# One record table that every chunk scatters into, in place of two that alternate

### What does this kernel compute?

```python
h = jnp.maximum(_layernorm(x, axis=-1), 0.0)
x = x + gat(h, edge_index, W_w, W_b, a)          # softmax over the edges of a source node, sum of alpha * Wh[dst]
h = jnp.maximum(_layernorm(x, axis=-1), 0.0)
deg = jnp.zeros((R, N)).at[edge_type, dst].add(1.0)
h_all = jnp.einsum('nd,rdo->rno', h, W_r)
msg = h_all[edge_type, src] / deg[edge_type, dst][:, None]
x = x + jax.ops.segment_sum(msg, dst, num_segments=N) + h @ W0_w.T + W0_b
```

### What was edited?

There is one table for each of the two sorts. A chunk waits for the landing of all scatters ahead of it, a stage buffer is free by the same single count, half as many rows are zeroed, and half as many are loaded behind the sort, where the addition of the two tables is gone. The scratch tiles of that stage lie behind the loaded records and no longer over them.

```diff
-        records = [[nc.dram_tensor(f"records{s}_{i}", [GRANS + JL * P, 2 * GRAN], F32, kind="Internal").ap()
-                    for i in range(2)] for s in range(SORTS)]
+        records = [nc.dram_tensor(f"records{s}", [GRANS + JL * P, 2 * GRAN], F32, kind="Internal").ap() for s in range(SORTS)]
...
-                        for i in range(2):
-                            rows = records[s][i].rearrange("(g r) w -> g (r w)", r=GPG)
-                            for g in range(0, GROUPS + JL * P // GPG, P):
-                                m = min(P, GROUPS + JL * P // GPG - g)
-                                sp.dma_start(rows[g:g + m, :], zero[0:m, :]).then_inc(zeroed, 16)
+                        rows = records[s].rearrange("(g r) w -> g (r w)", r=GPG)
+                        for g in range(0, GROUPS + JL * P // GPG, P):
+                            m = min(P, GROUPS + JL * P // GPG - g)
+                            sp.dma_start(rows[g:g + m, :], zero[0:m, :]).then_inc(zeroed, 16)
...
-                            if n >= 2:
-                                g.wait_ge(scattered[n % 2], 16 * JL * (n // 2))
+                            if n >= 1:
+                                g.wait_ge(scattered, 16 * JL * n)
                             for j in range(JL):
-                                g.indirect_dma_start(records[s][n % 2], bass.IndirectOffsetOnAxis(ap=dest[s][:, n % CHUNKS, j:j + 1], axis=0),
-                                                     stage[i % STAGES][:, c, j, :], None, compute_op=ALU.add).then_inc(scattered[n % 2], 16)
+                                g.indirect_dma_start(records[s], bass.IndirectOffsetOnAxis(ap=dest[s][:, n % CHUNKS, j:j + 1], axis=0),
+                                                     stage[i % STAGES][:, c, j, :], None, compute_op=ALU.add).then_inc(scattered, 16)
...
                         if i >= STAGES:
-                            for m in range(2):
-                                act.wait_ge(scattered[m], 16 * JL * CPB // 2 * (i - STAGES + 1))
+                            act.wait_ge(scattered, 16 * JL * CPB * (i - STAGES + 1))
...
-        rec_in = [carve([SQ, 2 * GROUP]) for _ in range(2)]
+        rec_in = carve([SQ, 2 * GROUP])
...
-        lay = Carve()
+        lay = Carve(carve.at)
...
-                        for i in range(2):
-                            rows = records[s][i][0:GRANS, :].rearrange("(g r) w -> g (r w)", r=GPG)
-                            sp.dma_start(rec_in[i][0:m, n, :], rows[q * P:q * P + m, :]).then_inc(rec_ld, 16)
+                        rows = records[s][0:GRANS, :].rearrange("(g r) w -> g (r w)", r=GPG)
+                        sp.dma_start(rec_in[0:m, n, :], rows[q * P:q * P + m, :]).then_inc(rec_ld, 16)
...
-                    v.wait_ge(rec_ld, 32 * len(blocks))
+                    v.wait_ge(rec_ld, 16 * len(blocks))
...
-                        v.tensor_tensor(rec_in[0][0:m, i, :], rec_in[0][0:m, i, :], rec_in[1][0:m, i, :], ALU.add).then_inc(rec_sum, 1)
-                        v.wait_ge(rec_sum, i + 1)
-                        both = rec_in[0][0:m, i, :].rearrange("g (r f w) -> g f r w", f=2, w=GRAN)
+                        both = rec_in[0:m, i, :].rearrange("g (r f w) -> g f r w", f=2, w=GRAN)
```

More of the change, by code:

```diff
@@ L264, in build @@
                  "values", "lo_hots", "compact", "staged"))
-            scattered = [sem(f"scattered{i}") for i in range(2)]
+            scattered = sem("scattered")
             ALLB = SORTS * BATCHES
-            ZEROS = 16 * SORTS * 2 * -(-(GROUPS + JL * P // GPG) // P)
+            ZEROS = 16 * SORTS * -(-(GROUPS + JL * P // GPG) // P)
             def batch_columns(i):
@@ L340, in _ @@
                             n = i * CPB + c
-                            if n >= 2:
-                                g.wait_ge(scattered[n % 2], 16 * JL * (n // 2))
+                            if n >= 1:
+                                g.wait_ge(scattered, 16 * JL * n)
                             for j in range(JL):
-                                g.indirect_dma_start(records[s][n % 2], bass.IndirectOffsetOnAxis(ap=dest[s][:, n % CHUNKS, j:j + 1], axis=0),
-                                                     stage[i % STAGES][:, c, j, :], None, compute_op=ALU.add).then_inc(scattered[n % 2], 16)
-                    for i in range(2):
-                        g.wait_ge(scattered[i], 16 * JL * ALLB * CPB // 2)
+                                g.indirect_dma_start(records[s], bass.IndirectOffsetOnAxis(ap=dest[s][:, n % CHUNKS, j:j + 1], axis=0),
+                                                     stage[i % STAGES][:, c, j, :], None, compute_op=ALU.add).then_inc(scattered, 16)
+                    g.wait_ge(scattered, 16 * JL * ALLB * CPB)
                 @block.scalar
@@ L762, in build @@
         rel_i = lay([GROUPS * SUB], I32)
-        assert lay.at <= SQ * 2 * GROUP * 2
         with ExitStack() as ps:
             pV = [psum(ps, f"pV{i}", [P, SUB, P]) for i in range(2)]
-            rec_ld, rec_sum, rec_ready, rec_ps, rec_mv, p3 = sem("rec_ld"), sem("rec_sum"), sem("rec_ready"), sem("rec_ps"), sem("rec_mv"), sem("p3")
+            rec_ld, rec_ready, rec_ps, rec_mv, p3 = sem("rec_ld"), sem("rec_ready"), sem("rec_ps"), sem("rec_mv"), sem("p3")
             blocks = [(s, q) for s in range(SORTS) for q in range(QG)]
```

### Where does the old version spend its time?

The page is one execution under the profiler, slowest core; times in us unless marked ns, Lnnn a source line. Parts: engine busy times, 40 slices in busy tenths (PEclk is TensorE's granted clock), DMA queues, the critical chain, the costliest instruction groups (busy, mean ns, idle before and its releaser), DMA issues. The chain is left out here.

```text
span 4757.5 us, 86560 instructions
## 1 busy us (share of the span) xinstructions
PE 3932.9 (83%) x23728; PEld 3131.7 (66%) x23729; DVE 2776.3 (58%) x7470; ACT 1368.1 (29%) x4239; POOL 2769.7 (58%) x2633
## 2 busy tenths in 40 slices
PE   3488887399999999999729999998877877777776
PEld 1366666399999999999714444445666666666654
DVE  8565665587787787787574444444444444444442
ACT  0222322165565565565402111111111111111110
POOL 0066667377777777777302222223777777777773
PEclk8677766599899899998859999998787777777776
DMA  4112112244444444436732332233433333333368
GB/s 129 30 15 17 17 16 14 79 101 102 101 102 102 100 101 101 101 100 89 83 91 124 130 134 123 123 139 113 101 99 101 97 100 99 100 99 100 99 88 114
DMA packets 188775, 436.94 MB, mean 92 GB/s; under 512 B 81340, under 2 KB 111252, under 8 KB 182420
## 3 DMA queue, kind: packets, MB, share of 16 engines
q0 software_dynamic: 132864, 286.77, 29.8%
q1 hardware_dynamic: 55828, 149.09, 8.3%
HBM read 311.98 MB, written 123.72 MB: 92 GB/s over the span
## 5 line engine op out<-in xcount | busy, mean ns | idle before, releaser
L878 POOL DMA_INDIRECT arena<-wh_table,idx_ring x1072 | 1084.8, 1012 | 403.9 <-issue 314.5
L1297 POOL DMA_INDIRECT arena<-rel_table,idx_ring x1072 | 1085.2, 1012 | 335.8 <-issue 314.0
L1345 PE MATMUL rA<-arena 128*128 128x256 f32 x2144 | 764.3, 519 | 326.5 <-issue 195.4
L1345 PEld LDWEIGHTS rA<-arena 128*128 128x128 f32 x2144 | 532.2, 260 | 436.8 <-issue 282.9
L1252 PE MATMUL qH<-arena,hT 128*128 128x512 f32 x1568 | 688.0, 596 | 0.0
L344 POOL DMA_INDIRECT records<-arena,dest x208 | 421.5, 2027 | 421.9 <-ACT arena L388 353.8
L896 ACT ACTIVATE arena<-arena,expo 128x128 f32<-128x128 bf16 x2144 | 652.4, 390 | 6.2 <-DVE expo L1023 6.2
L956 PE MATMUL pA<-arena 128*128 128x129 f32 x4288 | 608.2, 301 | 0.9 <-ACT arena L896 0.9
L1116 POOL TENSOR_TENSOR inv_deg<-inv_deg,arena 128x16 f32 x268 | 176.0, 657 | 726.6 <-ACT arena L1219 577.8
L1392 DVE TENSOR_TENSOR X<-X,rA 128x256 f32 x268 | 112.8, 421 | 784.0 <-PE rA L1345 782.6
L956 PEld LDWEIGHTS pA<-arena 128*128 128x128 f32 x4288 | 562.6, 212 | 1.1 <-ACT arena L896 1.1
(11 more groups left out here) (224 smaller groups left out, 5517.3 us busy)
## 6 DMA issues: line engine op xcount, KB each, us to landing
rel_table<-arena SPq DMA_DIRECT2D x49, 2048.0 KB, 6.3
arena<-wh_table,idx_ring POOLq DMA_INDIRECT x1072
arena<-rel_table,idx_ring POOLq DMA_INDIRECT x1072
wh_table<-proj SPq DMA_DIRECT2D x49, 130.0 KB, 1.9
arena<-wh_table SPq DMA_DIRECT2D x49, 130.0 KB, 2.0
X<-in_x SPq DMA_DIRECT2D x1, 6144.0 KB
out<-X SPq DMA_DIRECT2D x1, 6144.0 KB
arena<-steps_dram SPq DMA_DIRECT2D x2, 2600.0 KB, 15.1
```

The lines of the kernel that those rows point to most:

```text
L878: g.indirect_dma_start(G[sl][:, c, :], None, wh_table, bass.IndirectOffsetOnAxis(ap=idx_ring[sl][:, c:c + 1], axis=0)).then_inc(got[sl], 16)
L1297: g.indirect_dma_start(G1[sl][:, c, :], None, rel_table, bass.IndirectOffsetOnAxis(ap=idx_ring[sl][:, c:c + 1], axis=0)).then_inc(got1[sl] ...
L1345: last = pe.matmul(qA[sl][:, 0:DIM], W1[sl][:, c, :], G1[k.slot(RING)][:, c, :], start=(c == 0), stop=(c == SUB - 1))
```

### How fast was the old version?

| what | value |
|---|---|
| median of 3 runs | 4761.63 us |
| the profiled execution | 4759.16 us |
| its span | 4757.5 us |
| busy share PE / DVE / ACT / POOL | 83% / 58% / 29% / 58% |
| mean granted TensorE clock of the span | 0.824 |
| scatters, L344: count, busy | 208, 421.5 us |
| scatters: first and last start | 227.8, 844.2 us |

### What was expected?

The end of GpSimd's scatter chain in the sort was taken to set the path. 28 us of unabsorbed waits less 14 us saved behind the sort made it 14 us slower, about 4775 us, range 4757 to 4806 us.

### What happened to the run time?

Change in run time: +0.61%.

| | before | after |
|---|---|---|
| median of 9 runs | 4760.14 us | 4783.80 us |
| lowest, highest | 4746.84, 4764.61 us | 4773.47, 4822.11 us |
| the profiled execution, its span | 4759.16, 4757.5 us | 4783.80, 4782.0 us |
| scatters: first and last start | 227.8, 844.2 us | 220.0, 884.9 us |
| first work on loaded records | 868.9 us | 902.2 us |

The kernel became slower: the ratio is 1.0061, with a 95% interval from 1.0035 to 1.0087. The medians lie 23.7 us apart.

The account below looks back on a forecast made before the run.

Parts of the forecast that it names:

- the slack: GpSimd's waits for staged batches in the sort: about 134 us absorb most of 156 us, leaving 25 to 35, say 28.
- the start of the sort: Zeroing ahead of the first scatter at 227.8 us: done long before, so halving it gives nothing.
- The price of a wait: GpSimd's scatters in the sort: waiting for the neighbour's landing costs about 1.5 us for each of 104 chunks, 156 us.
- landings count from the start of the instruction: Scatters on GpSimd: a landing comes 3.1 us behind the scatter's start, so the next chunk starts about 3.4 us behind.
- The floor that the prediction gave for the tail alone: Behind the last batch, staged at 813.6 us: 17 scatters (8.5 chunks) follow back to back, at least 13 us more.
- Behind the sort: Loads with half the bytes save about 7 us; six vanished additions on VectorE's chain save 7 us.
- The way to the other side: GpSimd's slack absorbs all but an 11 us tail, the wake-up is free, 14 us saved behind win: 4758 us.
- the wake-up: GpSimd's restart after a landing: 3.1 us plus wake-up, say 3.4 us; if free, 1.25 us a chunk.

### Why was the prediction right, and where its terms missed?

The prediction said slower by about 14 us, 4775 us, in a range from 4757 to 4806 us. The kernel became slower by 23.7 us, 4783.8 us. The direction and the mechanism hold. The term for the slack was mis-sized by 20 us and the start of the sort, put at nothing, gave 8 us back; that the two partly cancelled is luck.

**The main cause.** With one table, GpSimd must wait for the landing of each chunk's scatters before it issues the next chunk's. With the new waits alone, on one count and with both tables, both loads and the addition kept, the kernel took 4794.87 us against 4761.17 us, 34 us more (ratio 1.0086, interval 1.0054 to 1.0118). With the storage alone (one of the two tables zeroed and loaded, no addition, the old waits) it took 4750.20 against 4761.26 us, 11 us less (ratio 0.9981, interval 0.9967 to 0.9995). That kernel leaves out half of the records, so its total is rough; in its trace 13.7 us were saved up to the first gather. 34 less 11 is 23, beside the 23.7 us of the change; the intervals, 26 to 56 us and 2 to 16 us, are wider than that agreement. It is the wait and not the shared table: landings have a median of 3.1 us with one table and 3.1 to 3.2 us with two.

**The price of a wait**, said to be 1.5 us for each of 104 chunks, 156 us: right. The trace has 98 waits for a landing with 184.3 us in place of 0.30 us each, 155 us more, 1.58 us a wait. That landings count from the start of the instruction also held: the usual next start is 1.55 + 1.7 = 3.25 us behind the last one.

**The slack**, said to be 134 us, with 25 to 35 us left over, 28 in the sum: this is the step that failed in size. GpSimd's waits for staged batches fell from 128.4 to 16.0 us, and its gaps without a releaser by 31.9 us. Of both, 29 us are the usual 0.30 us of the 98 gaps that became landing waits, so 115 us were absorbed. The idle time therefore grew by 40.0 us (196.5 to 236.5 us), and the scatters' busy time by 8.5 us (421.5 to 430.0 us), which the prediction held constant. Together the scatters stretch over 664.9 us from first start to last in place of 616.4, 48.5 us more, not 28. Read by batches: from the sixth to the 23rd a batch is staged every 25.3 us and GpSimd now needs 26.7 us, so that it falls back by 24 us over 17 batches; 31.7 us of the 48.5 were lost when the 23rd of 26 batches began, the other 16.8 us in the last four. The floor that the prediction gave for the tail alone, 13 us, was near the 16.8 us measured. The larger part came ahead of the tail, where slack in one batch does not pay for waits in another; the prediction had compared totals only.

The 26.7 us are the average of one trace and include scatters that took up to 8.7 us to issue. In the kernel with the new waits alone, GpSimd kept the pace of the staging from the second batch to the 15th (25.1 us each) and then fell back in one batch of 35 us; its scatters stretched over 652.5 us. What lengthens single scatters therefore has a part in the loss, and no run separates it from the waits.

That no slack was left is shown by the kernel in which each of the two scatters of a chunk waits for the one ahead: another 104 waits made it 4951.13 us, 167 us above the changed kernel, and stretched its scatters by 158.8 us, 1.5 us a wait, in full. That nothing absorbs a wait in the tail is shown by taking it from the last 16 chunks of a kernel in which all wait: those chunks then took 57.4 us in place of 86.2.

**The start of the sort**, said to gain nothing: the reason given, that the zeroing was done long before, held. With the zeroing halved and the old waits the first scatter started at 232.0 us, later than the 227.8 of before. But in the changed kernel it started at 220.0 us, and these 7.8 us offset part of the miss. Of them 6.5 us arise in the preparation of the sort, where VectorE waits for the load of a small table from HBM. The timeline of the kernel after:

```profile
136.28 2.92 DVE L536 SCALAR_TENSOR_TENSOR arena<-arena,gid 128x2600 f32<-128x2600 f32 x1 [11.98 <-DMA arena<-steps_dram]
```

And of the kernel before:

```profile
142.77 2.92 DVE L540 SCALAR_TENSOR_TENSOR arena<-arena,gid 128x2600 f32<-128x2600 f32 x1 [18.66 <-DMA arena<-steps_dram]
```

This wait is 11.9 to 12.0 us in the three kernels that have one table for each sort, and 17.2 to 18.7 us in the five that have two, whatever their waits and zeroing. It is not all that sets the start: the first scatter came at 220.0 to 224.3 us in the three and at 224.1 to 232.0 us in the five. What in the layout of one table moves the load was not tried, and stays open.

**Behind the sort**, said to save 7 us of loads and 7 us of additions: right. The loads went from 15.8 to 8.8 us, and from the last scatter to the first gather it is 14.9 us less.

The sum of the milestones in the two traces is 48.5 less 7.8 less 14.9, 25.8 us at the first gather, and 24.5 us at the end of the span.

**The way to the other side** (the slack absorbs all but 11 us, so that the 14 us saved win, 4758 us) would have needed a GpSimd that still waits for batches until the tail. After 349.8 us it waited for none. Nor was the wake-up free: the median gap of 1.70 us is 1.40 us more than the usual 0.30.

### What carries over to other kernels?

Compare a new wait with the cadence of the stage that feeds the engine, and not with the engine's idle time in total: here 1.4 us too much on average in a batch of 25.3 us became a backlog that was still there at the end, and behind the last batch of the feeding stage each wait counts whole. Where two copies of a buffer exist to keep writes apart, price both halves by themselves: here the second copy costs about 11 us (load and addition) and buys about 34. And where an engine is really held by a wait, keep it the only one ahead of the instruction: a count for each table, or a redundant wait that is always met, made the gap 0.5 us longer.

### What did the runs show of the hardware?

**A wait that holds GpSimd costs about half a microsecond more when a second one, already met, stands beside it.** With one wait ahead of a scatter, the gap behind the neighbour's last scatter has a median of 1.70 to 1.79 us in three kernels; with two (the staged batch as well, a second table's count, or the zeroing that ended long before) it is 2.25 to 2.27 us. A third adds nothing that shows: 2.28 us (17 chunks) with the second table's count and the staged batch, 2.25 us (21 chunks) with the zeroing and the staged batch. And two waits that are both met cost nothing. The kernel before has two ahead of the first chunk of a batch; its last batch had been staged at 813.6 us, and it starts without delay:

```profile
831.24 1.55 POOL L344 DMA_INDIRECT records<-arena,dest  x1 [0.30 <-issue]
```

On the critical path the redundant wait at 103 chunks made the kernel 26 us slower. The Trainium skill, "Perfetto Trace Analysis", section "Identifying Dependency Chains", says that instructions which wait on several engines may have semaphore instructions inserted ahead of them for the further waits. The trace counts no such instruction as busy. Half a microsecond with a second wait agrees with one of them; that a third adds nothing does not agree with one at that price for each further wait. The mechanism stays open.

**Issuing a scatter takes longer only beside VectorE instructions.** The timeline of the kernel after:

```profile
473.93 6.42 POOL L342 DMA_INDIRECT records<-arena,dest  x1 [1.66 <-DMA records<-arena,dest]
...
475.10 1.22 DVE L609 TENSOR_TENSOR arena<-arena 128x2048 f16<-128x2048 f16 x1
...
476.40 1.22 DVE L614 TENSOR_TENSOR arena<-rowid,field 128x2048 f16<-128x2048 f16 x1
...
477.67 1.22 DVE L614 TENSOR_TENSOR arena<-rowid,field 128x2048 f16<-128x2048 f16 x1
...
484.92 1.55 POOL L342 DMA_INDIRECT records<-arena,dest  x1 [1.68 <-DMA records<-arena,dest]
486.77 1.55 POOL L342 DMA_INDIRECT records<-arena,dest  x1 [0.30 <-issue]
```

Laid over each other, the rows of both engines give the same in all eight traces: the scatters with no VectorE instruction beside them (91 to 117 of 208) take 1.55 us, and all the time above that is in the others, 99 us in the kernel before, 108 us after and 86 us with the redundant wait. About 20 of the others take 1.55 us too. ScalarE does not have this effect: of the 99 scatters without VectorE in the kernel after, 55 lie beside ScalarE instructions. So the busy time of GpSimd changes with where a delay puts its instructions against VectorE's. In these sums lie the 8.5 us which the change added and the 22 us which the redundant wait gave back. This is read from what overlaps; no kernel was run in which the VectorE work was moved, and whether a kernel could set these shifts stays open. The Trainium skill, "SBUF — State Buffer", section "Who interferes with whom", has a VectorE instruction with two SBUF inputs contend with a GpSimd instruction that reads SBUF, as the second input comes through the read interface that the two engines share. The scatter reads its row numbers from SBUF, and the trace agrees: 47 of the longer scatters in the kernel after have only TENSOR_TENSOR instructions of VectorE beside them, which have two inputs, and the two 1.55 us scatters above have none beside them.

**Executions of the changed kernel spread more**: from 4773 to 4822 us, and before from 4747 to 4765 us, in 9 runs each. The kernels with two tables and the new wait, by one count or by two, spread by 31 to 33 us in 4 runs each, the one with the redundant wait by 13 us in 4, and the kernel before by 26 us in 13 other runs. So the spread does not simply follow the number of waits. What makes the spread no trace shows, as one execution of each kernel was profiled.
